# Ternary weights by Sign, parameters through memory, a condition chain shared with ScalarE, norms in two groups of two tiles, and new orders

## The edit

- Ternary weights: GpSimd scales and rounds, and the clipping pass goes; ScalarE writes the bf16 weights as Sign(w - ROUND) in place of VectorE's subtraction.
- Condition chain: the squares, the two rounding passes, the copies of the transposed input and the products of the first three steps go from VectorE to ScalarE. Two passes ahead of the last product become one.
- Parameters: the 32 x 768 result is written to a scratch tensor in memory and read back by 32 transfers, one for each sequence, each repeated over its 32 tokens; the split in three parts, the one-hot products and their copies go.
- Every norm: statistics of two tiles, then of the other two; GpSimd takes each pair on its own; the normalising pass waits for its pair alone.
- All four strings of MERGES are new. In VectorE's string the last entry of the background, with which the parameters are done, is the 211th of about 390 (before, the same work was about the 254th of 399).

```diff
-SPREAD_FROM = 18 + len(CHAIN_AT)
-SPREAD_AT = spread(2 * TILES * HALVES, range(SPREAD_FROM, SPREAD_FROM + 8))
-SLOTS = SPREAD_FROM + 8
+SLOTS = 18 + len(CHAIN_AT)
...
-MERGES = {...
+MERGES = {...
...
-        pparts = w3c[0:3 * B, 4608 - OUT6:4608]
-        ptmp = w0[0:B, 6 * P:12 * P]
...
-        onehot = w0[0:3 * B, 0:NTOK // 2].bitcast(BF16)
+        a_mod = w0[0:B, 0:OUT6]
...
@@ sync
+            sp.wait_ge(S("params_ready"), 1)
+            sp.dma_start(mods, a_mod).then_inc(S("mods_out"), 16)
+            sp.wait_ge(S("mods_out"), 16)
             for c in range(HALVES):
-                sp.wait_ge(S("gated", c), nth("gated", 1))
-            sp.dma_start(onehot, onehot_in).then_inc(S("onehot_in"), 16)
+                for q in range(SEQ):
+                    t, s = q // PER, q % PER
+                    sp.dma_start(dmod[c][T * s:T * (s + 1), t, :], mods[c * SEQ + q:c * SEQ + q + 1, :].broadcast_to([T, OUT6]))\
+                      .then_inc(S("dmod_in", c), 16)
...
@@ gpsimd
             def norm(use, c, eps):
-                pool.wait_ge(S("norm_stats", c), nth("norm_stats", use))
-                power(rstd[c][:], veps[c][:], mv[c][:, :, 1], 1.0, eps, TILES, S("norm_rstd", c))
+                for part in range(2):
+                    two = slice(2 * part, 2 * part + 2)
+                    pool.wait_ge(S("norm_stats", c), nth("norm_stats", 2 * use + part))
+                    power(rstd[c][:, two], veps[c][:, two], mv[c][:, two, 1], 1.0, eps, 2, S("norm_rstd", c))
...
                     nc.gpsimd.tensor_scalar(w3[:, at:at + n], w3[:, at:at + n], winv[:, w:w + 1], ROUND, ALU.mult, ALU.add)\
-                      .then_inc(S("w_scaled"), 1)
-                    pool.wait_ge(S("w_scaled"), i + 1)
-                    nc.gpsimd.tensor_scalar(w3[:, at:at + n], w3[:, at:at + n], ROUND + 1.0, ROUND - 1.0, ALU.min, ALU.max)\
                       .then_inc(S("w_rounded"), 1)
...
@@ scalar
+                for i in CLIP_AT.get(slot, ()):
+                    _, at, n = PIECES[i]
+                    act.wait_ge(S("w_rounded"), i + 1)
+                    nc.scalar.activation(w3q[:, at:at + n], w3[:, at:at + n], ACT.Sign, bias=C("unround"))\
+                      .then_inc(S("w_ready"), 1)
+                what, *args = CHAIN_AT.get(slot, ("none",))
+                if what == "measure":
...
+                    chain_squares(n + (n == 4), chain_src(n))
+                elif what == "rms":
...
+                    chain_squares(4, a_y[:, 0:OUT6])
+                elif what == "quantise":
...
+                    act.wait_ge(S("chain_factor"), n + 1)
+                    nc.scalar.activation(a_r[:, 0:width], a_z[:, 0:width], ACT.Identity, bias=C("round")[0:B, :],
+                                         scale=a_st[:, n + (n == 4), 6:7]).then_inc(S("chain_round"), 1)
+                    act.wait_ge(S("chain_round"), n + 1)
+                    nc.scalar.activation(a_q[:, 0:width], a_r[:, 0:width], ACT.Identity, bias=C("unround")[0:B, :])\
+                      .then_inc(S("chain_q"), 1)
+                elif what == "multiply" and args[1] == 0:
...
+                    last = nc.scalar.activation(a_qT[:, 0:full, :], src_b[:, 0:full * B].rearrange("p (j s) -> p j s", j=full),
+                                                ACT.Copy)
...
+                elif what == "take" and args[0] < 3:
...
+                    nc.scalar.activation(dst, psF[0:B, P:P + w], ACT.Copy, scale=a_st[:, n, 7:8])\
+                      .then_inc(S("chain_taken"), 1)
...
-                for k in SPREAD_AT.get(slot, ()):
-                    c, t, part = k // (2 * TILES), k // 2 % TILES, k % 2
-                    act.wait_ge(S("dmod_ps"), k + 1)
-                    nc.scalar.activation(dmod[c][:, t, part * 384:(part + 1) * 384], psF[:, 0:384], ACT.Copy)\
-                      .then_inc(S("dmod_sb"), 1)
+
+            def chain_squares(k, src):
+                nc.scalar.activation(a_r[:, 0:src.shape[1]], src, ACT.Square, accum_out=a_st[:, k, 0:1])\
+                  .then_inc(S("chain_ss"), 1)
...
@@ vector
             def norm_stats(use, c, srcs):
-                for t in range(TILES):
-                    v = done(V.bn_stats(stats[c][:, t, :], srcs(c, t)))
-                after(v)
-                for t in range(TILES):
-                    last = V.bn_aggr(mv[c][:, t, :], stats[c][:, t, :])
-                last.then_inc(S("norm_stats", c), 1)
+                for part in range(2):
+                    for t in (2 * part, 2 * part + 1):
+                        v = done(V.bn_stats(stats[c][:, t, :], srcs(c, t)))
+                    after(v)
+                    for t in (2 * part, 2 * part + 1):
+                        last = V.bn_aggr(mv[c][:, t, :], stats[c][:, t, :])
+                    last.then_inc(S("norm_stats", c), 1)
 
             def norm_apply(use, c, srcs):
-                dve.wait_ge(S("norm_stats", c), nth("norm_stats", use))
-                dve.wait_ge(S("norm_rstd", c), nth("norm_rstd", use))
+                dve.wait_ge(S("norm_stats", c), nth("norm_stats", 2 * use + 1))
...
                 for t in range(TILES):
+                    if t % 2 == 0:
+                        dve.wait_ge(S("norm_rstd", c), nth("norm_rstd", 2 * use + t // 2))
...
             def params():
 
                 dve.wait_ge(S("chain_taken"), product(4, CHAIN[4][3] - 1))
...
-                v = done(V.tensor_copy(pparts[0:B, :], a_y[:, 0:OUT6]))
...
-                V.tensor_copy(pparts[2 * B:3 * B, :], ptmp).then_inc(S("params_ready"), 1)
+                    last = V.tensor_scalar(a_mod[:, j * P:(j + 1) * P], a_mod[:, j * P:(j + 1) * P], 1.0, None, ALU.add)
+                last.then_inc(S("params_ready"), 1)
...
-                for i in CLIP_AT.get(slot, ()):
-                    _, at, n = PIECES[i]
-                    dve.wait_ge(S("w_rounded"), i + 1)
-                    V.tensor_scalar(w3q[:, at:at + n], w3[:, at:at + n], ROUND, None, ALU.subtract).then_inc(S("w_ready"), 1)
...
-                        dve.wait_ge(S("dmod_sb"), 2 * TILES * (c + 1))
+                        dve.wait_ge(S("dmod_in", c), 16 * SEQ)
...
@@ tensor
-                for k in SPREAD_AT.get(slot, ()):
...
-                    mm(psF[:, 0:384], onehot[:, tile * P:(tile + 1) * P], pparts[:, part * 384:(part + 1) * 384],
-                       start=True, stop=True).then_inc(S("dmod_ps"), 1)
```

More of the change, by code:

```diff
@@ L112 @@
 W3_LOADS = 8
-def spread(n, slots):
-    return {s: range(n * k // len(slots), n * (k + 1) // len(slots)) for k, s in enumerate(slots)}
 def by_columns(slots):
@@ L187 @@
 BACKGROUND = [("mods", 0), ("mods", 1)] + [("background", slot) for slot in range(SLOTS)]
[L190 to L205, removed]
@@ new lines @@
+MERGES = {"PE": ("01001000111001bb00bb11010011110b0110001b00000100100110111bb110b00b00bbb1000111001b00bb11100b01001111"
+                "111b11110bbb0001110bb0011bbb1b0b10b1bbb01001bbbbb0100bbbb010110bbb01011001011bb010010100000010b00b01"
+                "011b11100100011100010101110001111001111000000001110111001111111110000001100111b000000110011110011111"
+                "000001010110010111010100111101100000001000000111001100111000110011111111111100001101101b111"),
+          "DVE": ("010b01100010011b00111111000001100001bb0b000000111bbb111100b1b0010000000000b1bbb11111111b0bb110110011"
+                "01001111011bbbb1b1b000bbbbb10bbb11110bb00bb00b110bb0bb0110bb101b01b0b0111b0010100001110000000111100b"
+                "0b11b0001bb00111110000011001101011000000011111111100010000001111101111000101011000111000110000101111"
+                "1110001001111100010011110001110000110111000000000001111001110001111010011111100110011111111"),
+          "ACT": ("01b100000111bb010000b110111101b000000100b00b110111bb111b0000101111bb0b11000000000b110b0000111011111b"
+                "b1bbb00b0111bb1b01b111b00b0100bb011b1bbb111111bbbbbb0000001bbb11bb10b0000b00b00010111100b0100000010b"
+                "11101011000011111b1b00010010111001111110000010001110011100001110011111000000011000001111111101100100"
+                "1110100011011100100111100000000110111000110000111100011000011100111001111101110011110011111"),
+          "POOL": ("bb001011000b1000001111100011010000000000b10010b000100110011bbbb1111111bbbb11110b11b11111100000111000"
+                "bb0000bbb111111101bbbbbbb00bbbb01bbb101bb10b000b111bbbbb00000111100b10b11011111001010011100000000010"
+                "101011111111111100100000100000b00010111111001111001000b000bbb111101110110000000011111100000000101111"
+                "0110100011111000001111000000011001110000001111100100011111110110000100111001110001111111b11")}
@@ L210, in merged @@
     return [todo[whose].pop(0) for whose in MERGES[engine]]
-SIGNALS = {"norm": ["norm_stats", "norm_rstd"], "apply": ["xn_ready"] * TILES + ["xnT_ready"], "shift": ["scaled", "shifted"],
+SIGNALS = {"norm": ["norm_stats"] * 2 + ["norm_rstd"] * 2, "apply": ["xn_ready"] * TILES + ["xnT_ready"], "shift": ["scaled", "shifted"],
```

(111 more changed lines are left out.)

## The program it belongs to

```python
def _weight_quant(w):
    scale = 1.0 / jnp.clip(jnp.mean(jnp.abs(w)), 1e-05)
    return jnp.clip(jnp.round(w * scale), -1, 1) / scale

def _act_quant(x):
    scale = 127.0 / jnp.clip(jnp.max(jnp.abs(x), axis=-1, keepdims=True), 1e-05)
    return jnp.clip(jnp.round(x * scale), -128, 127) / scale

def _bitlinear(x, w, nw, b=None):
    xn = x * jax.lax.rsqrt(jnp.mean(jnp.square(x), axis=-1, keepdims=True) + 1e-08) * nw
    y = _act_quant(xn) @ _weight_quant(w).T
    return y if b is None else y + b

def _layernorm(x, eps=1e-06):
    m = jnp.mean(x, axis=-1, keepdims=True)
    v = jnp.mean(jnp.square(x - m), axis=-1, keepdims=True)
    return (x - m) * jax.lax.rsqrt(v + eps)

# layer 3
cc = jax.nn.silu(c)
h = _bitlinear(cc, wa0, na0)
h = _hgrn_mlp(h, wa1, na1, wa2, na2)          # silu(gate) * y between two products
h = _bitlinear(h, wa3, na3, ba3)
h = _rmsnorm(h, wr, 1e-06)
params = _bitlinear(h, wa4, na4, ba4)          # 32 x 768
s_msa, sc_msa, g_msa, s_mlp, sc_mlp, g_mlp = jnp.split(params, 6, axis=1)
mx = _layernorm(x) * (1 + sc_msa[:, None, :]) + s_msa[:, None, :]
...
```

## The kernel as it stood

| what | value |
|---|---|
| time, median of 3 runs | 300.97 us (300.6 to 303.07) |
| the profiled execution's own time | 301.36 us |
| its span | 299.6 us |
| busy: PE / VectorE / ScalarE / GpSimd | 195.4 / 222.6 / 145.5 / 103.3 us |
| mean granted clock of TensorE | 0.753 of full speed |
| chain that ended last | VectorE 32%, PE 16%, ScalarE 10%, issue 8%, GpSimd 7% |
| table loads of ScalarE | 10, 1,283 ns each |
| normalising pass (L849) over X, 128 x 128, whole execution | median 343 ns |

### One profiled run, no edit

The page is one execution under the profiler, slowest core; times in us unless marked ns, Lnnn a source line. Parts: engine busy times, 40 slices in busy tenths (PEclk is TensorE's granted clock), DMA queues, the critical chain, the costliest instruction groups (busy, mean ns, idle before and its releaser), DMA issues.

```text
span 299.6 us, 6799 instructions
## 1 busy us (share of the span) xinstructions
PE 195.4 (65%) x2665; PEld 113.3 (38%) x2667; DVE 222.6 (74%) x632; ACT 145.5 (49%) x331; POOL 103.3 (34%) x143
## 2 busy tenths in 40 slices
PE   0597898889893844576997477876455743337452
PEld 0464565444361733134563333422233521113241
DVE  4757534476789998799879789748785488886983
ACT  2048453776540120002563312465779865568872
POOL 8421000037687945344101141303330343242630
PEclk9999555799997565579898979999755555555957
DMA  7755572000001000000000000000000000000001
GB/s 232 323 162 165 161 190 70 0 2 0 0 6 27 0 4 2 0 0 5 2 4 2 0 2 1 1 0 0 0 2 0 1 0 1 0 0 0 21 0 53
DMA packets 4671, 10.79 MB, mean 36 GB/s; under 512 B 656, under 2 KB 2848, under 8 KB 4480
## 3 DMA queue, kind: packets, MB, share of 16 engines
q1 hardware_dynamic: 4320, 10.10, 10.8%
q10 hardware_dynamic: 288, 0.25, 0.3%
q0 software_dynamic: 32, 0.02, 0.0%
HBM read 9.84 MB, written 0.52 MB: 35 GB/s over the span
## 4 chain that ended last, share of the span: by engine, by line
DVE 32%; PE 16%; ACT 10%; issue 8%; POOL 7%; DVEq 0%; another core or an unknown queue 0%; POOLq 0%; ACTq 0%
DVE stats L837 3%; DVE w3q L1016 3%; ACT w L690 3%; DVE xn L849 2%; PE psA L1323 2%; POOL rstd L561 1%; DVE X L1158 1%; PE psB L1323 1%; DVE mx L1221 1%; PE psD L1316 1%; PE psF L1364 1%; DVE mv L840 1%; ACT kbd L761 1%; POOL rms L561 1%; DVE vbd L1272 1%
## 5 line engine op out<-in xcount | busy, mean ns | idle before, releaser
L559 POOL TENSOR_SCALAR veps<-mv 128x4 f32<-128x4 f32 x16 | 4.2, 260 | 80.3 <-DVE mv L840 80.3
L690 ACT ACTIVATE w<-vbd,const,afac 128x128 f32<-128x128 f32 x40 | 16.4, 494 | 7.5 <-DVE afac L1067 7.5
L569 POOL TENSOR_TENSOR xm<-xs,modB 128x512 f32<-128x512 f32 x10 | 11.4, 1141 | 23.7 <-DVE xs L1107 23.7
L1316 PE MATMUL psD<-const,pr 128*128 128x128 f32 x64 | 14.3, 371 | 6.9 <-ACT pr L806 6.9
L849 DVE TENSOR_SCALAR xn<-X,mv,rstd 128x128 f32<-128x128 f32 x40 | 15.5, 449 | 2.9 <-issue 2.3
L561 POOL TENSOR_TENSOR rstd<-veps,const 128x4 f32<-128x4 f32 x16 | 16.5, 1033 | 1.3
L1323 PE MATMUL psA<-const,xn 128*128 128x128 f32 x40 | 11.0, 374 | 8.4 <-DVE xn L849 8.4
L1316 PEld LDWEIGHTS psD<-const,pr 128*128 128x128 f32 x64 | 10.9, 192 | 11.7 <-ACT pr L806 9.5
L729 ACT ACTIVATE kbd<-psB,cols 128x512 f32<-128x512 f32 x8 | 5.5, 686 | 18.8 <-PE psB L1475 18.8
L1124 DVE TENSOR_REDUCE smax<-psD 128x16 f32<-128x512 f32 x8 | 5.5, 689 | 11.8 <-PE psA L1436 10.6
L715 ACT ACTIVATE pr<-sub 128x512 f32<-128x512 f32 x16 | 9.8, 626 | 9.1 <-DVE sub L1128 9.1
(11 more groups left out here) (283 smaller groups left out, 646.0 us busy)
## 6 DMA issues: line engine op xcount, KB each, us to landing
w<-w_in SPq DMA_DIRECT2D x8, 584.0 KB, 3.8
w<-w_in SPq DMA_DIRECT2D x1, 1152.0 KB, 9.8
w<-w_in SPq DMA_DIRECT2D x2, 384.0 KB, 6.4
w<-w_in SPq DMA_DIRECT2D x1, 768.0 KB, 7.1
rows<-rows_in SPq DMA_DIRECT2D x1, 768.0 KB, 8.7
X<-x_in SPq DMA_DIRECT2D x2, 256.0 KB, 4.5
out<-X SPq DMA_DIRECT2D x4, 128.0 KB, 1.9
arows<-arows_in SPq DMA_DIRECT2D x1, 504.0 KB, 7.5
```

The costliest lines, as they stand in the source:

```text
L569: nc.gpsimd.tensor_tensor(seqs(xm[c][:]), seqs(xs[c][:]), over_tokens(modB[:, m, :], c), ALU.add)\
L690: nc.scalar.activation(zr3[3 * c + slot][:, t * P:(t + 1) * P], z3[3 * c + slot][:, t * P:(t + 1) * P], ACT.Identity, bias=C("round"), sca ...
L1316: last = nc.tensor.transpose(bank[:, t * P:(t + 1) * P], src(t), ident)
```

## Measured

New time over old: 0.9236, so faster.

| | before | changed |
|---|---|---|
| median | 300.79 us (299.43 to 303.07, 4 runs) | 281.98 us (277.44 to 286.18, 4 runs) |
| ratio | 1 | 0.9236, 95% interval 0.9134 to 0.9339 |
| span of the profiled execution | 299.6 us | 282.8 us |

The ratio puts the changed kernel at 278.0 us beside the 300.97 us of before: 23 us faster, where 14 were forecast. This ratio sets the shorter executions of the changed kernel (277.44 and 278.61 us) against longer ones of the kernel before, which in two later series of seven also took 293.54 and 294.14 us once each, so like against like the change is worth 15 to 17 us. In both profiled executions TensorE's granted clock was 0.50 between 30 and 50 us, so their spans, 299.6 and 282.8 us, can be compared.

A forecast was written before the change was run, and what follows sets the result against it. The prediction took VectorE to bound the kernel between 75 and 206 us. From 301 us it took 11 us for work leaving VectorE and 3 us for the split norm: 287 us, 8 in 10 between 280 and 296.

The forecast's parts named there:

- VectorE bounds the stretch from 75 to 206 us: Between 75 and 206 us VectorE was taken as the bound: 110 of 131 us busy, most of the chain of waits.
- 24 us of work leave VectorE: In that stretch, weight passes (10.4 us), condition-chain work (about 9) and the parameters' split (4.8) were to leave VectorE.
- Of these, 11 us shorten the time: Between 75 and 206 us, a little under half of VectorE's removed 24 us was to shorten the time: 11 us.
- The parameters are hidden: The 32 transfers through memory were to end far ahead of the norm that reads them; no size given.
- The split norm saves 3 us: In the 16 norms, an earlier start (0.7 us) and last tile (some 0.8 us), gained in full by perhaps four: 3 us.
- The way to slower: On ScalarE, Sign's own table would cost two 1.28 us loads per eight slots: 20 us, ending near 306; slower 0.06.

## Looking back

### Why the prediction had the direction right and the cause wrong

The main cause of the measured gain is the new order of the two halves of tokens from layer 2 on. With everything else of the change in place and only this order as before, the kernel took 293.4 us, against 277.4 to 286.2 for the changed kernel; counted from the end of layer 1 it lost 16.4 of the 19.7 us that the change had gained there. The other way round, the kernel before with its condition chain left out fell from 291.5 to 278.4 us when it was given this order alone, with no Sign and no split norm.

The measured 23 us are in part not the work of the change: between the two profiled executions, with the same granted clock of 0.50 from 30 to 50 us, the spans went from 299.6 to 282.8 us, 17 us. That the forecast 14 us lie near these 17 is luck, since they were the sum of two terms, 11 and 3 us, that the runs hardly bear out, and the order, which brought 13 to 16 us, was not in the sum.

- **VectorE bounds the stretch from 75 to 206 us: only half right.** It had the most busy time there (110 of 131 us), but in layer 2's MLP it was idle for 11 of 45 us. In the kernel before, the last product of half 0 there started 13.1 us after its GELU, since it stood behind products of half 1, of the chain and of the spreading in TensorE's list, and VectorE was idle for the last 4.3 us of it. With the chain left out it is plain: a GELU done at 181.85 us, its product started at 190.19 us, VectorE idle for 6.88 us. In the new order the two are 0.8 us apart.
- **24 us of work leave VectorE: right.** Its busy time fell from 222.6 to 197.4 us.
- **Of these, 11 us shorten the time: this step failed.** With all the code changes and the old order from layer 2 on, the kernel took 164.3 us from the end of layer 1 to its own end, against 167.6 before: 3.3 us, less than a third of the 11. Layer 1 ended at 131.98 us before and 134.90 us after in executions with the same half-clock stretch, so Sign and the freed GpSimd pass bought no visible time ahead of layer 2 either (the orders ahead of it are new too, and what those cost or gave was not separated). With the transfers through memory as the only change the kernel gained 1 to 2 us. Taking a fixed share of an engine's removed busy time as gain is what went wrong: the engine ran in a fixed order, and with the chain's passes left out it waited 6.88 us for a product where it had waited 4.3 us with them.
- **The parameters are hidden: right.** They left at 162.5 us, landed by about 182.7 us (an estimate from the issues and the median 2.3 us to landing), and their first use was at 187.75 us.
- **The split norm saves 3 us: this step failed.** The power over two columns was sized well (0.7 us expected, 717 ns measured). But with the norms joined again the kernel was no slower (280.6 us median against 282.0; 146.6 against 147.9 us after layer 1). VectorE's wait for the powers was 8.7 us joined and 5.8 us split, and the time shows nothing of it.
- **The way to slower, that Sign (which now writes the ternary weights on ScalarE) needs its own tables: did not happen.** ScalarE had ten table loads before and ten after, 1,283 ns each, and none was made for the 17 Sign passes, which ran from 67.6 to 87.7 us: the two loads in that stretch (76.4 and 77.9 us) have their counterparts in the kernel before (71.6 and 73.1 us). The Trainium skill, in "ScalarE: Activation LUTs", section "Table sets: the hidden batching unit", says that cheap functions (relu, copy, identity, abs) appear in every set as filler; in this trace Sign behaved like one of them.
- **What the sum had no term for.** The new orders were read only for where the background ends. That they also change how the two halves pass each other in layer 2 was worth 13 to 16 us, more than the 3.3 us of all the code without it.

The layer's order is a matter of the queues, since each engine takes its list strictly from the front: with its input ready, the product above stood for 8.3 us behind others. The Trainium skill, in "PSUM — Partial Sum Buffer", section "Engine vs sequencer instructions", says that VectorE's, ScalarE's and GpSimd's queues are strict FIFO and that products start and complete in program order. The trace agrees with its 8.3 us for the products.

How far the code made this order usable stays partly open. The chain of five condition products costs 7.9 us of the time after layer 1 in the kernel before (the spreading of its result included) and 2.5 us in the changed one, so moving it earlier and off VectorE is worth about 5 us together with the order. With the chain left out of both, the changed kernel and the kernel before in the new order took 145.4 and 146.5 us after layer 1: all the rest of the change together is worth about 1 us there. Whether the kernel before could have had the new layer 2 with its chain still in the middle of it was not tried, and neither Sign nor the move of the chain to ScalarE was taken back alone.

### What to carry to other kernels

When a change comes with new instruction orders, treat the order as a change of its own: walk the two streams through the layer where they meet, and look for ready work that stands behind the other stream's work that is not ready. Work taken off the busiest engine is worth only the waits that it ended; look in the timeline for what that engine waits for next before a share of it is booked as gain.
To find which of several bundled changes counts, compare the same landmark (a residual addition) in both traces first; here it pointed to layer 2, which has no pass of the ternary weights in it and does not read the parameters. It could not tell the order from the chain, which both lie in that layer: for that the order was exchanged alone, in both directions.

### What the runs showed of the hardware

- TensorE's granted clock can differ between executions of the same instructions. Between 30 and 50 us, in the attention of layer 0, it was 0.50, TensorE's lower level of 1.2 GHz, in the profiled execution of the changed kernel, and 0.96 in that of the changed kernel with the old order from layer 2 on, although both run the same instructions up to layer 2. Layer 1 ended at 134.9 and 126.7 us. Before the clock fell, TensorE was busy for 6.6 of the 10 us from 20 to 30 us in the first, and for 7.9 in the second, where it stayed up. But in the kernel before it was busy for 8.4 of these 10 us, and the clock was 0.50 afterwards all the same. Why one execution kept its clock was not found.

Windows of the two kernels (changed; changed with the old order from layer 2 on):

```profile
30.00:50.00 20.00, 18.39 (x355) 12.39 (x354) 9.38 (x23) 9.25 (x24) 0.00 (x0) 0.50 0.51 154
```

```profile
30.00:50.00 20.00, 15.66 (x464) 10.49 (x464) 9.99 (x17) 14.68 (x35) 0.00 (x0) 0.96 0.60 180
```

- A row of 3 KB repeated over 32 partitions (96 KB written) costs SyncE 0.50 us to issue (16.07 us for 32; 14.71 us, 0.46 us each, in the kernel before with these transfers alone) and lands in 2.3 us; 32 of them are bound by the issue.
- GpSimd's power over 128 partitions took 544 ns for one column, 717 ns for two and 1,033 ns for four, so two powers over two columns cost it 0.4 us more than one over four.
